# Rotating q and k through a ScalarE copy, a DMA half swap and a GpSimd product

## What was changed

For a q or k block ScalarE copies `p_proj` with bias and scale into `raw`. SyncE then issues two DMAs that swap the 64-partition halves of `raw` into `by_sin`. VectorE keeps only the cosine product, after ScalarE's copy. GpSimd multiplies `by_sin` with the sine and adds it to `by_cos`, one step later than before; the rounding on ScalarE and the low half on GpSimd move by the same step. A small table `b_now` of the head's biases is loaded with its weights, and the sine table is scaled for the copy.

```diff
+            def swap(h, k):
+                b, what = k // 3, k % 3
+                if what == 2:
+                    return
+                sp.wait_ge(raw_done, 2 * NB * h + 2 * b + what + 1)
+                sp.dma_start(by_sin[what][0:64, :], raw[what][64:P, :]).then_inc(swapped[what], 16)
+                sp.dma_start(by_sin[what][64:P, :], raw[what][0:64, :]).then_inc(swapped[what], 16)
...
+                if got := filler_at(h, i, 1, prev):
+                    swap(got[0], got[2])
                 if i == LOAD_AT and prev is not False:
                     load(h + 2, parity)
...
+                v.wait_ge(raw_done, 2 * NB * h + 2 * b + what + 1)
                 cols = slice(b * 512, (b + 1) * 512)
-                v.scalar_tensor_tensor(by_cos[k % 2][:, :], p_proj[:, :], bqk_at(0, P, what, h), cos[:, cols], ALU.add,
-                                       ALU.mult).then_inc(cos_done, 1)
-                v.scalar_tensor_tensor(by_sin[k % 2][0:64, :], p_proj[64:P, :], bqk_at(64, P, what, h), sin[0:64, cols],
-                                       ALU.add, ALU.mult).then_inc(cos_done, 1)
-                v.scalar_tensor_tensor(by_sin[k % 2][64:P, :], p_proj[0:64, :], bqk_at(0, 64, what, h), sin[64:P, cols],
-                                       ALU.add, ALU.mult).then_inc(proj_read, 1)
...
+                v.scalar_tensor_tensor(by_cos[k % 2][:, :], p_proj[:, :], bqk_at(what, h), cos[:, cols], ALU.add,
+                                       ALU.mult).then_inc(proj_read, 1)
...
+            def raw_projection(h, parity, k):
...
+                act.wait_ge(proj_done, no + 1)
+                wait(act, turned_done, 2 * NB * h + 2 * b + what - 1)
+                act.activation(raw[what][:, :], p_proj[:, :], ACT.Identity, bias=b_now[parity][:, what:what + 1],
+                               scale=1.0 / WS).then_inc(raw_done, 1)
...
             def step(h, parity, i, prev):
                 behind = lagged(h, i, LAG, prev)
+                if got := filler_at(h, i, 1, prev):
+                    raw_projection(got[0], (parity + got[1]) % 2, got[2])
                 if i < NT:
                     abs_and_sign(h, parity, i, (0,))
...
-                if got := filler_at(h, i, 1, prev):
+                if got := filler_at(h, i, 2, prev):
                     proj_high(got[0], (parity + got[1]) % 2, got[2])
...
+                nth = 2 * NB * h + 2 * b + what
+                cols = slice(b * 512, (b + 1) * 512)
+                pool.wait_ge(swapped[what], 32 * (NB * h + b + 1))
+                pool.tensor_tensor(by_sin[what][:, :], by_sin[what][:, :], sin[:, cols], ALU.mult).then_inc(sin_done, 1)
                 pool.wait_ge(proj_read, no + 1)
-                pool.wait_ge(cos_done, 2 * (2 * NB * h + 2 * b + what + 1))
-                pool.tensor_tensor(by_cos[k % 2][:, :], by_cos[k % 2][:, :], by_sin[k % 2][:, :], ALU.add).then_inc(turned_done, 1)
+                pool.wait_ge(sin_done, nth + 1)
+                pool.tensor_tensor(by_cos[k % 2][:, :], by_cos[k % 2][:, :], by_sin[what][:, :], ALU.add).then_inc(turned_done, 1)
...
             def step(h, parity, i, prev):
-                filler = filler_at(h, i, 1, prev)
+                filler = filler_at(h, i, 2, prev)
                 if filler:
                     rotate(filler[0], filler[2])
```

More of the change, by code:

```diff
@@ L106, in embed_phase @@
 def embed_phase(nc, d, x_hi, x_lo, early):
-    ident, mask, cos, sin, bqk, bv, w_in, w_hi, w_lo = early
+    ident, mask, cos, sin, bqk, bv, b_now, w_in, w_hi, w_lo = early
     with ExitStack() as ctx:
@@ L285, in _ @@
             for dst, src in ((mask[:, :], d["mask"]), (cos[:, :], d["cos"]), (sin[:, :], d["sin"]), (bqk[:, :, :], d["bqk"]),
+                             (b_now[0][:, :], d["bqk_of"][0]),
                              (bv[0][:, :], d["bv"][0:1, :].to_broadcast([P, P]))):
@@ L294, in _ @@
                                ACT.Copy).then_inc(hi_done, 1)
-            act.wait_ge(tables_in, 80)
+            act.wait_ge(tables_in, 96)
 def attention_phase(nc, d, x_hi, x_lo, early):
-    ident, mask, cos, sin, bqk, bv, w_in, w_hi, w_lo = early
+    ident, mask, cos, sin, bqk, bv, b_now, w_in, w_hi, w_lo = early
     with ExitStack() as ctx:
@@ L311, in attention_phase @@
         by_sin = [sb(f"by_sin{i}", [P, 512]) for i in range(2)]
+        raw = [sb(f"raw{i}", [P, 512]) for i in range(2)]
         q_hi = [sb(f"q_hi{i}", [P, T], F16) for i in range(2)]
@@ L342, in attention_phase @@
         proj_done = sem("proj_done")
-        cos_done = sem("cos_done")
+        raw_done = sem("raw_done")
+        swapped = [sem(f"swapped{i}") for i in range(2)]
+        sin_done = sem("sin_done")
         proj_read = sem("proj_read")
@@ L419, in group_at, with bqk_at @@
             return None if prev is None else (h - 1, 1, g + 4)
+        def bqk_at(what, h):
+            return bqk[:, what, h:h + 1] if isinstance(h, int) else bqk[:, what, bass.ds(h, 1)]
         def filler_at(h, i, by, prev):
@@ L441, in load @@
                              d["bv"][bass.ds(n, 1), :]).to_broadcast([P, P])).then_inc(w_loaded, 16)
+                sp.dma_start(b_now[parity][:, :], d["bqk_of"][n] if isinstance(n, int) else
+                             d["bqk_of"][bass.ds(n, 1)].rearrange("a p w -> (a p) w")).then_inc(w_loaded, 16)
             load(1, 1)
@@ L475, in inverses_in @@
                     inv_row_in[g % 2], 16)
+            def swap(h, k):
[5 more added lines that the diff above has]
+                sp.dma_start(by_sin[what][64:P, :], raw[what][0:64, :]).then_inc(swapped[what], 16)
             load_piece(0, 0)
             load_piece(0, 1)
+            for k in range(NPB):
+                swap(0, k)
             def step(h, parity, i, prev):
@@ L485, in step @@
                 if prev is False and i == 2:
-                    sp.wait_ge(w_loaded, 32 * H)
+                    sp.wait_ge(w_loaded, 48 * H)
                     load_wo(0)
@@ L756, in w_high @@
             def w_high(n):
-                act.wait_ge(w_loaded, 32 * n)
+                act.wait_ge(w_loaded, 48 * n)
                 wait(act, proj_done, NPB * n)
                 act.activation(w_hi[:, :, :, :], w_in[:, :, :, :], ACT.Copy, scale=WS).then_inc(w_hi_done, 1)
+            def raw_projection(h, parity, k):
+                no = NPB * h + k
+                b, what = k // 3, k % 3
+                if what == 2:
+                    return
+                act.wait_ge(proj_done, no + 1)
+                wait(act, turned_done, 2 * NB * h + 2 * b + what - 1)
+                act.activation(raw[what][:, :], p_proj[:, :], ACT.Identity, bias=b_now[parity][:, what:what + 1],
+                               scale=1.0 / WS).then_inc(raw_done, 1)
             def proj_high(h, parity, k):
@@ L820, in piece_high @@
                 act.activation(we_in[i % 2][:, :], we_in[i % 2][:, :], ACT.Copy, scale=WS).then_inc(we_hi_done, 1)
+            act.wait_ge(bias_scaled, 1)
             for k in range(NPB):
+                raw_projection(0, 0, k)
                 proj_high(0, 0, k)
@@ L1596, in build @@
                 [keep(to_attention, f"bv{i}", [P, P]) for i in range(2)],
+                [keep(to_attention, f"b_now{i}", [P, 2]) for i in range(2)],
                 keep(to_attention, "w_in", [P, 3, DC, P]),
@@ L1651, in host_layout @@
         "cos": np.concatenate([cos, cos]) * gain,
-        "sin": np.concatenate([-sin, sin]) * gain,
+        "sin": np.concatenate([-sin, sin]) * np.float32(QS),
         "bqk": np.ascontiguousarray(np.stack([bq[:, turn].T, bk[:, turn].T], axis=1)),
+        "bqk_of": padded(np.stack([bq[:, turn], bk[:, turn]], axis=2)),
         "wqkv": padded(wqkv),
```

## The program it belongs to

```python
q = jnp.einsum('bpd,hde->bphe', resid_pre, W_Q) + b_Q
k = jnp.einsum('bpd,hde->bphe', resid_pre, W_K) + b_K
v = jnp.einsum('bpd,hde->bphe', resid_pre, W_V) + b_V
q = _apply_rotary(q, cos, sin)      # outr = xr*c - xi*s ; outi = xr*s + xi*c
k = _apply_rotary(k, cos, sin)
scores = jnp.einsum('bqhd,bkhd->bhqk', q, k) / ATTN_SCALE
scores = jnp.where(causal[None, None], scores, jnp.zeros((), dtype=scores.dtype))
max_v = jnp.max(jnp.abs(scores), axis=-1, keepdims=True)
sgn = jnp.sign(scores)
attn_w = sgn * jnp.exp(sgn * scores - max_v)
attn = attn_w / (jnp.sum(jnp.abs(attn_w), axis=-1, keepdims=True) + 1e-06)
z = jnp.einsum('bkhd,bhqk->bqhd', v, attn)
```

## Baseline

| what | value |
|---|---|
| time, median of 3 runs | 2848.78 us (2846.28 to 2862.22) |
| the profiled execution, its span | 2844.72 us, 2842.8 us |
| busy in the span | PE 86%, DVE 76%, ACT 64%, POOL 66% |
| attention with all stages at work, 160 to 1700 us | PE 1369.73, DVE 1428.62, ACT 1314.19, POOL 1239.00 us busy of 1540 |
| store of z, 256 KB, issue to landing | 2.0 us median |

### One profiled run, no edit

One profiled execution on the slowest core, in us unless ns is written; L12 is line 12 of the kernel. 1 busy time (PEld: TensorE's weight loads), 2 busy tenths in 40 slices (PEclk: granted clock), 3 DMA queues, 4 the chain that ended last, 5 costly groups with the idle time before them and its releaser, 6 DMA issues. The chain is left out here.

```text
span 2842.8 us, 70790 instructions
## 1 busy us (share of the span) xinstructions
PE 2456.0 (86%) x23840; PEld 1723.1 (61%) x23840; DVE 2164.9 (76%) x4253; ACT 1818.6 (64%) x3683; POOL 1874.2 (66%) x1944
## 2 busy tenths in 40 slices
PE   7678988988988988888888888669988998999993
PEld 2356666666666666666666666444446666776772
DVE  6379998998998998998998999847774444454553
ACT  1188887887887887887887888820004444454551
POOL 5377887887887887887887887621105665666662
PEclk9889999999999999999999999889998999999997
DMA  5043233232232232222232232353308888888888
GB/s 171 32 119 102 56 90 86 58 91 84 61 91 82 64 91 77 68 89 79 64 91 78 68 91 77 94 192 128 117 35 204 195 212 205 204 177 202 174 194 241
DMA packets 206580, 329.30 MB, mean 116 GB/s; under 512 B 28800, under 2 KB 130048, under 8 KB 199744
## 3 DMA queue, kind: packets, MB, share of 16 engines
q1 hardware_dynamic: 167776, 231.23, 25.8%
q0 software_dynamic: 37632, 91.25, 16.3%
q10 hardware_dynamic: 864, 3.03, 0.3%
HBM read 374.06 MB, written 122.83 MB: 175 GB/s over the span
## 5 line engine op out<-in xcount | busy, mean ns | idle before, releaser
L897 POOL TENSOR_TENSOR a<-a,sign 128x512 f32<-128x512 f32 (+3 forms) x640 | 640.5, 1027 | 226.7 <-ACT a L790 209.5
L784 ACT ACTIVATE a<-p_score 128x512 f32<-128x512 f32 (+3 forms) x640 | 363.9, 569 | 106.9 <-PE p_score L550 106.1
L706 DVE SCALAR_TENSOR_TENSOR wt_lo<-p_turn,wt_hi 128x512 f16<-128x512 f32 (+3 forms) x640 | 369.8, 604 | 70.7 <-ACT wt_hi L801 63.1
L565 PE MATMUL p_turn<-ident_a,a 128*128 128x128 f32 x2176 | 346.6, 278 | 76.9 <-DVE wt_lo L706 65.4
L583 PE MATMUL p_z<-wt_hi,v_hi 128*128 128x128 f16 x2176 | 392.5, 222 | 18.2 <-DVE wt_lo L706 18.2
L1439 POOL DMA_INDIRECT scratch_sum<-y,tok_at x160 | 253.9, 1587 | 210.5 <-ACT y L1508 115.0
L583 PE MATMUL p_z<-wt_hi,v_lo 128*128 128x128 f16 x2176 | 392.7, 222 | 0.0
L583 PE MATMUL p_z<-wt_lo,v_hi 128*128 128x128 f16 x2176 | 392.7, 222 | 0.0
L565 PEld LDWEIGHTS p_turn<-ident_a,a 128*128 128x128 f32 x2176 | 259.4, 142 | 200.2 <-issue 95.4
L1469 PE MATMUL p_up<-xd_hi,wd 128*128 128x128 f16 x3840 | 343.0, 220 | 42.4 <-issue 16.9
L801 ACT ACTIVATE wt_hi<-p_turn 128x512 f16<-128x512 f32 (+3 forms) x640 | 355.6, 573 | 23.9 <-PE p_turn L565 22.3
(11 more groups left out here) (179 smaller groups left out, 6580.8 us busy)
## 6 DMA issues: line engine op xcount, KB each, us to landing
wd<-scratch_wsplit SPq DMA_DIRECT2D x160, 1280.0 KB
we_in<-in_wexp SPq DMA_DIRECT2D x256, 160.0 KB, 2.7
scratch_wsplit<-we SPq DMA_DIRECT2D x256, 160.0 KB, 2.3
inv_row<-scratch_inv SPq DMA_DIRECT2D x64, 256.0 KB, 3.4
scratch_z<-z_half SPq DMA_DIRECT2D x64, 256.0 KB, 2.0
zs<-scratch_z SPq DMA_DIRECT2D x16, 1024.0 KB, 11.0
w_in<-in_wqkv SPq DMA_DIRECT2D x16, 768.0 KB, 4.3
sum<-scratch_sum SPq DMA_DIRECT2D x8, 1024.0 KB, 10.0
```

Of the source, the lines that this page charges most:

```text
L565: last = pe.transpose(p_turn[s][:, j * P:(j + 1) * P], a[i % 4][:, (b + j) * P:(b + j + 1) * P], ident[:, :])
L706: v.scalar_tensor_tensor(wt_lo[p % 2][:, b:b + m, :], p_turn[(bank_no(p) + n) % 2][:, 0:m * P].rearrange("p (j n) -> p j n", j=m), PS, wt_ ...
L784: act.activation(a[i % 4][:, c0:c0 + w], p_score[s][:, 0:w], ACT.Abs, scale=SCORE).then_inc(abs_done, 1)
L897: pool.tensor_tensor(a[i % 4][:, cols], a[i % 4][:, cols], sign[i % 4][:, cols], ALU.mult).then_inc(signed_done, 1)
```

## A guess before measuring

VectorE was taken as fullest (554.9 of 600 us), with TensorE feeding everything; of TensorE's projection-bank waits, 95 us over the phase, 35 us counted as gain: 2848.8 - 35 = 2814 us, range 2755 to 2878.

## Measured

New time over old: 1.0109, so slower.

The changed kernel takes 2885.11 us (median of 4 runs, 2879.7 to 2893.12) against 2852.77 us for the kernel before, measured beside it. The ratio is 1.0109, with a 95% interval of 1.0081 to 1.0137: it is slower by 1.1%.

What follows compares the result with a forecast made beforehand.

Steps and rivals of the forecast that it cites:

- ScalarE's pass: In each q or k rotation: ScalarE gains a pass over the projection bank, about 0.57 us, 26 us in the window.
- the swap: Between ScalarE's copy and GpSimd's sine product: should land in 2 to 4 us, inside a step of about 6.6 us.
- VectorE was the fullest engine and its relief is worth something: Attention phase: VectorE busy 554.9 of 600 us; loses 1.50 us for each of 45 rotations, 67 us.
- counting a little over a third of TensorE's 95 us of waiting for the projection bank as gain: Attention phase: TensorE's waits for the single projection bank scale to 95 us of 1540; 35 us counted as freed.
- the loads that it summed over the window: Over 600 us after the change: VectorE near 488, ScalarE 538, GpSimd 541, beside TensorE's 532.
- The strongest way to a slower kernel: Rotation steps: GpSimd sets the pace, its split holds VectorE's read and TensorE; 0.3 us for each of 120 rotations, 2885 us.
- ScalarE's wait for the rotated k: Attention phase: ScalarE's wait of 24.0 us should shrink, since the sum no longer waits for VectorE.

## Review

### Why the prediction was wrong

**The outcome and its cause.** The forecast was 2814 us; the kernel took 2885.11, 1.1% more than the kernel before, which took 2852.77 beside it. The main cause is the product with the sine that went to GpSimd, 1.28 us for each q or k block. With that product left out of the changed kernel (q and k are then not rotated rightly) the time was 2818 us, a ratio of 0.9893 to before where the whole change has 1.0109: the product costs 2.2%. The second cause is that GpSimd's split of a block (the subtraction for its low half) comes a step later while `by_cos` still has two buffers, so that VectorE's next read of the projection bank waits for it, 42.7 us of 600. With a third buffer the changed kernel had a ratio of 1.0036, and the same third buffer in the kernel before changed nothing (0.9995).

**The account per head.** From one split of the weights to the next, over 14 heads:

| | us a head |
|---|---|
| before | 108.2 |
| relief of VectorE, with ScalarE's pass and the swap (changed kernel with neither cost: 103.7) | -4.4 |
| late split with two buffers (106.5 against 103.7) | +2.7 |
| product on GpSimd (111.0 against 106.5) | +4.5 |
| after | 111.0 |

The rows are differences of single profiled executions, in this order; taken the other way round the product costs 5.2 us (108.9 with three buffers against 103.7) and the late split 2.1. The relief is that of a kernel in which no engine multiplies with the sine.

**That VectorE was the fullest engine and its relief is worth something: right, its size partly by luck.** Two half-block products of together 1.50 us fewer were forecast, 67 us of a window of 600, and 66 were measured. But the slower kernel gets through fewer steps in 600 us. Per head VectorE lost 9.8 us (99.9 to 90.1) and not 8 x 1.50 = 12.0, mostly because its product with the mask grew from 545 to 665 ns, 1.9 us a head. With both costs away the kernel took 2774.88 us, a ratio of 0.9758, so the relief is worth at most 2.4%: it was seen only with the product left out. In its profile 13.6 us were gained before the first of the 14 heads, where no product with the sine is done either.

**The step that failed: counting a little over a third of TensorE's 95 us of waiting for the projection bank as gain.** TensorE waited 36.9 us of 600 for the bank before the change and 34.8 after. The bank needs a pass and one product, 1.5 us, in place of three products of together 2.25, but the read begins later. The prediction named both reasons, that GpSimd is without a gap in some steps and that the read must wait for a split a step later, and gave neither a price of its own; the loads that it summed over the window (488, 538 and 541 us beside TensorE's 532) looked level. They are an average over steps that differ. GpSimd worked 86.8 us of a head of 108.2 before the change, so 21.4 us were idle. Added up step by step from the timeline, about 12.6 us of them lay in the half of the steps that has no rotation, and 8.6 us in the eight steps with one, nearly all of it as the wait for VectorE's products, right before the sum. Of the steps of k blocks, 39 of 56 had less than 0.5 us of idle time. The eight products need 8 x 1.28 = 10.2 us. GpSimd's work rose by 9.8 us in all: 6.9 came out of the idle time (14.4 left), and the head became longer by 2.9. In the step of a k block with a long tile GpSimd works 8.0 us before and 9.6 after, without a pause.

**A wait that goes need not be a gain.** With a third `by_cos` buffer in the changed kernel TensorE's wait for the bank fell to 13.6 us of 600, and the kernel was still 0.4% slower than before. TensorE stood for the turned weights instead: before the turns and values together 41.7 us of 600, where it was 21.1 before the change.

**The strongest way to a slower kernel, GpSimd setting the pace and its split holding back VectorE's read, priced at 2885 us: this is what happened,** and both halves of it were shown. Slower had been given a chance of only 0.29. That the price meets the measured time to the microsecond is luck: its 0.3 us net for each rotation was not worked out from rows, and 2.9 us a head are 0.36 for each of eight. One more product of 1.27 us per rotation, put into the kernel before with nothing taken from VectorE, cost 95 us, part of it with TensorE at a granted clock of 0.97 in place of 0.99.

**The swap: right.** The two DMAs that exchange the halves, 128 KB each, landed 2.6 us after issue, where 2 to 4 had been forecast, and GpSimd's idle time put down to them is 0.7 us from 160 to 1700 us. What their traffic costs otherwise was not tried. The Trainium skill, page "SBUF — State Buffer", section "SBUF: two separate sides", says that engine ports and DMA ports are separate there and do not contend; no run here shows it by itself.

**ScalarE's pass: about a quarter too small.** Estimated at 0.57 us, as the pass that takes the absolute value, it took 0.74. The 570 ns are a mean over four widths; that pass took 634 ns at the full 512 columns. The Trainium skill, page "ScalarE: Activation LUTs", section "What ACT_TABLE_LOAD costs", gives about 280 ns + 0.833 ns per column for a pass whose bias is a column of values; for 512 columns that is an estimate of 0.71 us. The trace of the changed kernel, 738 ns, is near it, but without GpSimd's product the same pass took 858 ns, and 906 with a third buffer as well.

**ScalarE's wait for the rotated k: right in direction,** 24.0 us to 14.3 in the window; that for q rose from 20.1 to 23.9, so the two together gave 5.9 us.

**What stays open.** The kernel before with the shift alone took 2941.22 us, a ratio of 1.0323, more than the late split costs in the changed kernel. VectorE's waits for splits were only 15.4 us of 600 there; the chain from scores to exponentials had longer waits, and the granted clock was 0.95 in place of 0.99. Of the 6.6 us that a head was longer, 4.4 were TensorE's own work at that clock and 2.2 its idle time; what made the clock fall was not separated. ScalarE's pass and the swap were not priced alone: they are inside the relief of 4.4 us a head.

### What to carry to other kernels

When work moves from a full engine to one that is idle a fifth of the time, look at the timeline of the steps in which the work falls: idle time in other steps may not take it. When a wait is to be counted as gain, look for the one that would take over: here it was the wait for the turned weights. Where a stage moves one step later, count the buffers on it again, because a reader with two buffers becomes tied to the end of the step before. To price such a change, take each cost out of the changed kernel alone and both together: here they were 0.7% and 2.2% alone, 3.5% together, and the relief that they hid at most 2.4%.

### What the runs showed of the hardware

VectorE's product with the mask, 128x128 from two SBUF tiles, takes between 0.28 us and 1.29 us in the kernel before. This one runs inside a run of three GpSimd products that starts at 1215.74, each 1.15 us long:

```profile
1216.87 1.29 DVE L672 TENSOR_TENSOR a<-a,mask 128x128 f32<-128x128 f32 x1
```

```profile
1215.74 3.44 POOL L897 TENSOR_TENSOR a<-a,sign 128x512 f32<-128x512 f32 x3
```

It ends at 1218.16, about where the second of them does (1215.74 + 2 x 1.15 = 1218.04). With GpSimd fuller the mean of this operation rose from 545 ns to 665, as the groups of the two kernels, before and then after, from 1000 to 1600 us show:

```profile
L672 DVE TENSOR_TENSOR a<-a,mask 128x128 f32<-128x128 f32 x91 | 49.6, 545 | 0.9
```

```profile
L685 DVE TENSOR_TENSOR a<-a,mask 128x128 f32<-128x128 f32 x88 | 58.6, 665 | 3.8 <-ACT a L808 3.8
```

The Trainium skill, page "GPSIMD Engine Reference", section "Specifications", says that GpSimd shares its SBUF interfaces with VectorE, with contention for VectorE instructions with two SBUF inputs. These rows agree with it, though no run separates it from other causes. The rise is 0.12 us for each of 16 products in a head, 1.9 us. The mean was 664 ns in the changed kernel without GpSimd's product with the sine too, so this is no part of what that product costs; it lessens what the relief of VectorE brings.
